# Mixture of experts: all three experts for every token, or only the two chosen ones for each batch

### Which function is being tuned?

```python
def _L1_ffn_ref(h, gate_w, gate_b, w1, b1, w2, b2):
    pre = einsum('bsd,edf->ebsf', h, w1) + b1[:, None, None, :]
    act = stack([tanh(pre[0]), gelu(pre[1]), silu(pre[2])])
    expert_out = einsum('ebsf,efd->ebsd', act, w2) + b2[:, None, None, :]
    vision_len = int(s * 0.3)
    text_strength = mean(abs(h[:, vision_len:, :]), axis=(1, 2), keepdims=True)
    vision_strength = mean(abs(h[:, :vision_len, :]), axis=(1, 2), keepdims=True)
    modality_ratio = broadcast_to(text_strength / (vision_strength + 1e-08), (b, s, 1))
    gate_scores = softmax(concatenate([h, modality_ratio], -1) @ gate_w + gate_b, axis=-1)
    top_val, top_idx = top_k(gate_scores, 2)
    top_val = top_val / (sum(top_val, axis=-1, keepdims=True) + 1e-08)
    for i in range(2):
        j = top_idx[:, 0, i]
        moe_out = moe_out + top_val[..., i:i + 1] * expert_out[j, batch_idx]
    return moe_out
...
x = x + _L1_xattn_ref(_layernorm(x), ctx_4096, ctx_4096, pos_BxS2, mask_BxSxS2_ik0, Wq, Wk, Wv, Wo)
x = x + _L1_ffn_ref(_layernorm(x), gate_w, gate_b, w1, b1, w2, b2)
```

### What does the change do?

The first four blocks' gate is computed in the last steps of the attention and the other four's beside the first units; VectorE finds the rank of each expert for each block's first token. The work is cut into 16 units: unit u below 8 is block u with its chosen expert of higher number, unit u from 8 on is block u - 8 with the lower one. ScalarE and TensorE read the chosen numbers into registers, eight loads for each half of the gate on each of the two engines, and use them as offsets. For each unit ScalarE copies the chosen first matrix, 128x2048, to a fixed place; the first product is one f32 product of 128 columns per chunk pair (16 of them) in place of split ones of 512 columns; VectorE adds the bias; ScalarE computes tanh and the later function (silu in units 0 to 7, gelu in 8 to 15) for every unit, each with a scale of 1 or 0; VectorE adds the two; high and low part follow, and a split second product with the chosen matrix (12 fp32r products). VectorE adds the result, scaled by the share of the token. The second biases are added on their own in units 4 to 11. Only the three second matrices are split; the first ones are loaded whole during the attention. The splitting of x is left out. The table of the next layer is loaded earlier.

```diff
+        m.load_matrix(sp, 0)
+        m.load_matrix(sp, 1)
+        sp.wait_ge(S["rotated"], 10 * G)
+        m.load_first(sp)
+        m.load_matrix(sp, 2)
...
+            if not project and b == 6:
+                for row in range(4):
+                    m.logits(pe, row)
...
+            if not project and b == 6:
+                m.means(pe, 0)
             if not project and b == NB - 1:
-                pe.wait_ge(S["v_copied"], G * NB)
-                m.first_product(pe, 0, [0])
+                m.first_rows(pe, 0)
...
-        m.first_product(pe, 0, [1])
+        m.first_product(pe, 0)
         output(G - 1, NB - 1, range(R))
-        pe.wait_ge(S["y_added"], G * NB - 1)
...
+            if not project and b == NB - 1:
+                m.expert = m.read_picked(nc.scalar, 0)
+                m.copy_first(act, 0, m.expert[m.unit(0)])
...
+            if not project and b == NB - 1:
+                m.gate_exp(act, 0)
...
+            if early and b == NB - 1:
+                m.ranks(dve, last, 0)
...
+            if early and b == NB - 1:
+                m.masks(dve, last, 0)
             if before(g, b):
                 add(*before(g, b), last if b else None)
+            if early and b == 6:
+                m.front(dve, last, 0)
...
+    def unit(u):
+        return (u, 1) if u < NB else (u - NB, 0)
...
+    def logits(self, pe, b):
+        k = self.k
+        if b == 0:
+            k.arrived(pe, "f1_gw")
+        if b == 4:
+            pe.wait_ge(self.S["picked"], 1)
+        pe.wait_ge(k.xt_copied, NB * 3 + max(b, 3) + 1)
+        for c in range(C):
+            k.nc.tensor.matmul(k.ps[:, self.GATE_BANK, 4 * (b % 4):4 * (b % 4) + 4],
+                               self.xT[:, c // 2, 0, c % 2, b * P:(b + 1) * P], self.gw[:, c, :], start=c == 0, stop=c == C - 1)
...
+    def first_rows(self, pe, q):
+        k = self.k
+        pe.wait_ge(self.S["asked"], 2 * q + 1)
+        k.nc.tensor.matmul(k.ps[:, self.GATE_BANK, self.ROW0], self.row0[:, :],
+                           self.logit[:, 4 * q:4 * q + 4, :].rearrange("p b e -> p (b e)"), start=True, stop=True)\
+            .then_inc(self.S["row_ready"], 1)
+    def read_picked(self, eng, q):
+        eng.wait_ge(self.S["picked"], q + 1)
+        return {(b, s): eng.value_load(self.chosen[0:1, b, s:s + 1], min_val=0, max_val=1 + s)
+                for s in (1, 0) for b in range(4 * q, 4 * q + 4)}
+    def gate_exp(self, act, q):
+        act.wait_ge(self.S["asked"], 2 * q + 2)
+        p = self.prob[:, 4 * q:4 * q + 4, :]
+        self.k.nc.scalar.activation(p, p, ACT.Exp).then_inc(self.S["exped"], 1)
...
+    def ranks(self, dve, link, q):
+        v, row, more = self.k.nc.vector, self.row, self.more
+        rank = self.rank[:, 4 * q:4 * q + 4, :]
+        dve.wait_ge(self.S["row_ready"], q + 1)
+        link(v.tensor_copy(row[:, :, :], self.k.ps[:, self.GATE_BANK, self.ROW0].rearrange("p (b e) -> p b e", e=self.NE)))
...
+        v.scalar_tensor_tensor(self.chosen[:, 4 * q:4 * q + 4, :], rank[:, :, 1:3], 2.0,
+                               self.code[:, :].unsqueeze(1).to_broadcast([P, self.NG, 2]), ALU.is_lt, ALU.mult)\
+         .then_inc(self.S["picked"], 1)
...
+    def copy_first(self, act, u, expert):
+        S, A = self.S, self.attention
+        if u == 0:
+            act.wait_ge(S["w1_loaded"], 16 * self.NE)
+            act.wait_ge(A["s_ready"], 8 * NB)
+        elif u == 1:
+            act.wait_ge(A["ot_ready"], 8 * NB)
+        else:
+            act.wait_ge(S["pre_ready"], u - 1)
+        self.k.nc.scalar.copy(self.w1_of[:, u % 2, :, :], self.w1[:, expert, :, :]).then_inc(S["w1_copied"], 1)
+    def first_product(self, pe, u):
+        b = self.unit(u)[0]
+        S, A, k = self.S, self.attention, self.k
+        if u == 0:
+            pe.wait_ge(A["exp_ready"], self.R * (8 * NB - 1))
+        elif u == 1:
+            pe.wait_ge(A["exp_ready"], self.R * 8 * NB)
+        elif u == 2:
+            pe.wait_ge(A["pt_copied"], 8 * NB)
+        else:
+            pe.wait_ge(S["mixed"], u - 2)
+        pe.wait_ge(k.xt_copied, NB * 3 + max(b, 3) + 1)
+        pe.wait_ge(S["w1_copied"], u + 1)
+        for f in range(C):
+            for c in range(C):
+                last = k.nc.tensor.matmul(k.ps[:, self.PRE_BANKS[u % 3], f * P:(f + 1) * P],
+                                          self.w1_of[:, u % 2, c, f * P:(f + 1) * P],
+                                          self.xT[:, c // 2, 0, c % 2, b * P:(b + 1) * P], start=c == 0, stop=c == C - 1)
+        last.then_inc(S["pre_ready"], 1)
+    def second_product(self, pe, u, expert):
+        S, A, k = self.S, self.attention, self.k
+        if u == 0:
+            pe.wait_ge(S["w_low"], self.NE)
+            pe.wait_ge(A["low_ready"], NB + 8 * NB)
+        elif u < 3:
+            pe.wait_ge(A["y_added"], 8 * NB - 2 + u)
+        else:
+            pe.wait_ge(S["added"], u - 2)
+        pe.wait_ge(S["act_low"], u + 1)
+        for f in range(C):
+            last = split_product(k.nc, k.ps[:, self.OUT_BANKS[u % 3], :], [self.act_T[:, u % 2, part, f, :] for part in (HI, LO)],
+                                 [self.w2[:, expert, part, f, :] for part in (HI, LO)], f == 0, f == C - 1)
+        last.then_inc(S["out_ready"], 1)
+    def bias(self, dve, u):
+        b, s = self.unit(u)
+        dve.wait_ge(self.S["pre_ready"], u + 1)
+        after_first(dve, self.S["act_low"], u - 1)
+        self.k.nc.vector.tensor_tensor(self.z[:, u % 2, :].rearrange("p (c t) -> p c t", c=C),
+                                       self.k.ps[:, self.PRE_BANKS[u % 3], :].rearrange("p (c t) -> p c t", c=C),
+                                       self.b1_of[:, b, s, :].unsqueeze(2).to_broadcast([P, C, P]), ALU.add)\
+            .then_inc(self.S["biased"], 1)
+    def activate(self, act, u):
+        b, s = self.unit(u)
+        z, sc = self.z[:, u % 2, :], self.k.nc.scalar
+        act.wait_ge(self.S["biased"], u + 1)
+        sc.activation(self.k.ps[:, self.PRE_BANKS[u % 3], :], z, ACT.Tanh, scale=self.low[:, b, s:s + 1])\
+          .then_inc(self.S["acted"], 1)
+        sc.activation(z, z, self.LATER[s], scale=self.pick[:, b, s:s + 1]).then_inc(self.S["acted"], 1)
+    def mix(self, dve, u):
+        z = self.z[:, u % 2, :]
+        dve.wait_ge(self.S["acted"], 2 * u + 2)
+        self.k.nc.vector.tensor_tensor(z, self.k.ps[:, self.PRE_BANKS[u % 3], :], z, ALU.add).then_inc(self.S["mixed"], 1)
+    def act_high(self, act, u):
+        act.wait_ge(self.S["mixed"], u + 1)
+        after_first(act, self.S["out_ready"], u - 1)
+        self.k.nc.scalar.copy(self.act_T[:, u % 2, HI, :, :].rearrange("p c t -> p (c t)"), self.z[:, u % 2, :])\
+            .then_inc(self.S["act_high"], 1)
+    def act_low(self, dve, u):
+        dve.wait_ge(self.S["act_high"], u + 1)
+        low_part(self.k.nc.vector, self.act_T[:, u % 2, LO, :, :].rearrange("p c t -> p (c t)"), self.z[:, u % 2, :],
+                 self.act_T[:, u % 2, HI, :, :].rearrange("p c t -> p (c t)")).then_inc(self.S["act_low"], 1)
+    def add_out(self, dve, u):
+        b, s = self.unit(u)
+        dve.wait_ge(self.S["out_ready"], u + 1)
+        self.k.nc.vector.scalar_tensor_tensor(self.k.x[:, b, :], self.k.ps[:, self.OUT_BANKS[u % 3], :],
+                                              self.share_of[:, b, s:s + 1], self.k.x[:, b, :], ALU.mult, ALU.add)\
+            .then_inc(self.S["added"], 1)
+        dve.wait_ge(self.S["added"], u + 1)
+    def add_b2(self, dve, link, b):
+        if b == 0:
+            self.k.arrived(dve, "f1_b2")
+        for e in range(self.NE):
+            link(self.k.nc.vector.scalar_tensor_tensor(self.k.x[:, b, :], self.b2[:, e, :], self.weight[:, b, e:e + 1],
+                                                       self.k.x[:, b, :], ALU.mult, ALU.add))
...
+        m.low_chunks(pool, 8, 12)
...
+        m.first_product(pe, 1)
+        m.turn_row(pe, 6)
+        m.turn_row(pe, 7)
+        m.logits(pe, 4)
+        m.logits(pe, 5)
+        m.first_product(pe, 2)
+        m.logits(pe, 6)
+        m.logits(pe, 7)
+        m.means(pe, 1)
+        expert = m.read_picked(nc.tensor, 0)
+        m.second_product(pe, 0, expert[m.unit(0)])
+        m.first_rows(pe, 1)
+        m.first_product(pe, 3)
+        m.second_product(pe, 1, expert[m.unit(1)])
+        for u in range(4, NU):
+            m.first_product(pe, u)
+            if u == 6:
+                expert.update(m.read_picked(nc.tensor, 1))
+            m.second_product(pe, u - 2, expert[m.unit(u - 2)])
+        for u in (NU - 2, NU - 1):
+            m.second_product(pe, u, expert[m.unit(u)])
...
+        expert = m.expert
+        m.activate(act, 0)
+        m.copy_first(act, 1, expert[m.unit(1)])
+        m.copy_row(act, 6)
+        m.act_high(act, 0)
+        m.copy_first(act, 2, expert[m.unit(2)])
+        m.row_norm(act, 6)
+        m.copy_row(act, 7)
+        m.row_norm(act, 7)
         m.high_part(act, 2)
+        for u in range(1, NU):
+            m.activate(act, u)
```

(101 more changed lines are left out.)

374 lines of the change are left out of this document (123 added, 251 removed).

### What does the profiler show before the change?

One profiled execution on the slowest core, in us unless ns is written; L12 is line 12 of the kernel. 1 busy time (PEld: TensorE's weight loads), 2 busy tenths in 40 slices (PEclk: granted clock), 3 DMA queues, 4 the chain that ended last, 5 costly groups with the idle time before them and its releaser, 6 DMA issues. The chain is left out here.

```text
span 1267.5 us, 17406 instructions
## 1 busy us (share of the span) xinstructions
PE 1171.1 (92%) x5816; PEld 847.1 (67%) x5816; DVE 896.4 (71%) x1561; ACT 417.9 (33%) x1122; POOL 492.8 (39%) x463
## 2 busy tenths in 40 slices
PE   5999698899999999999999999979999889998886
PEld 4876554677777777777777777756788645544553
DVE  5588655877776767777676777775663678858996
ACT  4351111133223233222322232354333054411554
POOL 3282524644443343344444433223120214364552
PEclk9999799999999999999999999999999999998999
DMA  6000510110101001110100110202110120000001
GB/s 242 1 1 2 206 52 26 50 34 26 34 26 42 25 25 38 28 33 25 41 25 25 33 33 13 82 20 96 69 67 1 54 76 1 1 0 1 1 2 67
DMA packets 23769, 51.34 MB, mean 41 GB/s; under 512 B 4321, under 2 KB 5346, under 8 KB 22306
## 3 DMA queue, kind: packets, MB, share of 16 engines
q1 hardware_dynamic: 23714, 50.63, 12.0%
HBM read 48.52 MB, written 2.10 MB: 40 GB/s over the span
## 5 line engine op out<-in xcount | busy, mean ns | idle before, releaser
L916 POOL TENSOR_TENSOR a_qT<-a_turned 128x512 f32<-128x512 f32 x64 | 81.5, 1273 | 270.4 <-DVE a_turned L1171 270.3
L1100 ACT ACTIVATE a_prob<-ps,a_bias 128x128 f32<-128x128 f32 x256 | 90.7, 366 | 172.4 <-DVE a_bias L1203 172.4
L45 PE MATMUL ps<-a_xT,a_wq 128*128 128x512 f32 x320 | 138.3, 432 | 4.3 <-issue 4.3
L47 PE MATMUL ps<-a_xT,a_wq 128*128 128x512 f32 x320 | 126.9, 397 | 0.0
L46 PE MATMUL ps<-a_xT,a_wq 128*128 128x512 f32 x320 | 126.4, 395 | 0.0
L1196 DVE COPY_PREDICATED ps<-a_mask,a_fill 128x512 f32<-128x512 int32 x64 | 71.6, 1119 | 66.4 <-issue 66.2
L45 PE MATMUL ps<-a_wo,a_oT 128*128 (+1 forms) x256 | 112.0, 438 | 2.8 <-issue 1.4
L47 PE MATMUL ps<-a_wo,a_oT 128*128 (+1 forms) x256 | 101.5, 397 | 0.0
L128 POOL TENSOR_SCALAR varpe<-meanvar 128x1 f32<-128x1 f32 x64 | 30.9, 482 | 181.6 <-DVE meanvar L123 181.6
L46 PE MATMUL ps<-a_wo,a_oT 128*128 (+1 forms) x256 | 100.4, 392 | 0.0
L1018 PEld LDWEIGHTS ps<-a_kT,a_qT 128*128 128x128 f32 x512 | 65.7, 191 | 42.0 <-issue 39.0
(11 more groups left out here) (328 smaller groups left out, 2777.0 us busy)
## 6 DMA issues: line engine op xcount, KB each, us to landing
a_piece<-in_a_wq SPq DMA_DIRECT2D x32, 256.0 KB, 2.6
a_piece<-in_a_wo SPq DMA_DIRECT2D x32, 256.0 KB, 3.0
ctxT<-in_ctxT SPq DMA_DIRECT2D x5, 1024.0 KB, 7.4
ctxT<-in_f_w SPq DMA_DIRECT2D x4, 1024.0 KB, 6.8
x<-in_x SPq DMA_DIRECT2D x8, 256.0 KB, 8.4
f_w<-in_f_w SPq DMA_DIRECT2D x2, 1024.0 KB, 6.8
a_wk<-in_a_wk SPq DMA_DIRECT2D x8, 256.0 KB, 2.6
a_wv<-in_a_wv SPq DMA_DIRECT2D x1, 2048.0 KB, 11.9
```

What stands on the lines that cost most here:

```text
L45: nc.tensor.matmul(out, weights[HI], moving[HI], start=first, stop=False)
L47: return nc.tensor.matmul(out, weights[LO], moving[HI], start=False, stop=last)
L916: nc.gpsimd.tensor_tensor(dst, turned[:, slot, 0, :], turned[:, slot, 1, :], ALU.add)\
L1100: nc.scalar.activation(prob[:, slot, h, :], bank[:, h * P:(h + 1) * P], ACT.Exp, bias=bias[:, slot, h:h + 1], scale=scale, accum_out=total ...
```

### How fast was the old version?

| what | value |
|---|---|
| median of 3 runs | 1269.78 us (1268.72 to 1273.0) |
| the profiled execution | 1269.31 us, span 1267.5 us |
| busy over the span | PE 92%, DVE 71%, ACT 33%, POOL 39% |
| last product of the attention before the mixture (PE) | starts at 863.80 us |
| last product of the mixture (PE, L47) | starts at 1003.06 us |
| next work on PE (next layer, L1707) | starts at 1006.81 us, after 3.36 us idle |
| one small operation of the gate (DVE, 128x8 f32) | 0.17 us, the next starts 0.20 to 0.21 us after it |
| rounding one weight matrix (ACT CAST, 128x2048) | 1.90 to 1.91 us |
| rounding one chunk of activations (ACT CAST, 128x512) | 0.62 us |
| low part of one chunk (DVE, 128x512) | 0.69 us where nothing disturbs it |
| loading a table of functions (ACT_TABLE_LOAD) | 1.28 us, twice in the mixture (894.85 and 940.96 us) |
| row statistics of one block (DVE, two operations) | 0.69 us and 0.18 us |

### Faster or slower?

The kernel now needs 0.61% more time.

The changed kernel takes 1278.92 us (median of 5 runs, 1275.55 to 1280.34) against 1269.78 us for the kernel before. The ratio is 1.0061, with a 95% interval of 1.004 to 1.0081: it is slower, by 9 us by the medians and 7.7 us by the ratio, where 1257 us and a faster kernel were forecast. The profiled execution took 1280.34 us, the slowest of the five.

What follows compares the result with a forecast made beforehand. The chain of VectorE and ScalarE was to replace TensorE as the bound: units 121 us, drain 5, attention delay about 2, so 128 against 139, and 2 less from tables; gain about 13 us, 1257 us (1243 to 1268).

Steps and rivals of the forecast that it cites:

- the delay at the end of the attention and the first four units: First gate delays the attention's end by about 2 us; unit 0 takes 8, units 1 and 2 6.4 each, unit 3 11.
- the reads, named as the way to a slower kernel: 16 register reads each on ScalarE and TensorE, at 1 us on the path, would add about 30 us: 1286 us.
- A chance of 0.09 for slower: Chance given to the changed kernel being slower by over 0.3%; faster by over 0.3% had 0.85.
- the pace of the units: In the mixture: TensorE 6.0 us a unit; units 4 to 11 7.4 us with bias additions, 8.3 in two with row statistics.
- VectorE as the new bound: In the mixture, the dependency chain of VectorE and ScalarE replaces TensorE as the bound; gain about 13 us.
- A side remark of the forecast: In the mixture, by TensorE alone some 35 us of 139 would go: units 96 us, gate about 4.
- Tables loaded earlier, 2 us: Tables that are loaded earlier save 2 us more, beyond the 128 us against 139.
- 4 us had been put for the whole gate: On TensorE the gate was to take about 4 us, beside 96 us for the 16 units.

### Why was the prediction wrong?

**The main cause.** The changed kernel is slower, by 9 us by the medians and 7.7 us by the ratio, because ScalarE reads the chosen experts into registers one at a time, and twice does so with all of TensorE waiting behind it. The instructions of a read take 442 ns (277 for the load, 147 for arithmetic on the register, 18 for a check of its range), and a read starts 0.57 us after the last. Eight of them add 4.1 us of idle time on ScalarE in the last step of the attention, and eight more take the 4.7 us between the choice for the other four blocks, at 911.4 us, and the copy of weights at 916.06 us. With all 32 reads replaced by constants and all waits kept, the kernel took 0.9956 of the time before instead of 1.0061; with TensorE's 16 reads alone replaced it stayed at 1.0056. The difference between these two, 1.0% or 12.7 us (9 to 16 by the intervals), is what ScalarE's 16 reads cost once TensorE's are gone: more than the loss, so that the kernel without any reads is 0.44%, 5.6 us, faster than the one before. It is also more than their 16 x 0.57 = 9.1 us, since TensorE falls from 2.4 to 1.2 GHz behind the gaps. In the traces, without any reads, TensorE's waits before units 0 and 4 shrink from 2.47 and 6.20 us to 0 and 1.54, 7.1 us together, and the first products behind them from 5.2 and 5.5 us to 3.6, another 3.5 us.

**The step that failed: the delay at the end of the attention and the first four units.** The forecast held that the first gate would delay the attention's end by about 2 us and that units 0 to 3 would then take 8 + 2 x 6.4 + 11 = 32 us, so that unit 4 would start about 61 us after the last score product. The attention's end came 10.8 us later than before, unit 4 started 43.7 us after it, and so 81.4 us after the last score product. Those 20 us are the whole miss, together with the 2 us below. They were forecast as busy time of VectorE plus a few reads, as if each engine met its inputs in time. Two things were missing:

- the reads, named as the way to a slower kernel, at 1 us each and 1286 us. A read held ScalarE for 0.57 us and cost 0.8 us of the kernel's time; those of TensorE cost nothing that can be told. Only half of the reads so counted, and still they turned the result. The sum itself had them in units 3 and 4 alone: of its 22 us for the two, 2 x 6.4 for the units, 28 x 0.2 for small operations and 1.9 for a copy leave about 2 us for reads, where 12.7 were measured. A chance of 0.09 for slower was too small for a path that no row bore on.
- the order of the queues. Unit 1's weight copy stood behind unit 0's activations on ScalarE, these behind unit 0's bias on VectorE, and that behind the attention's last addition, which waited for TensorE:

```profile
874.86 0.69 DVE L1206 TENSOR_TENSOR x<-x,ps 128x512 f32<-128x512 f32 x1 [6.71 <-PE ps L47]
...
876.41 0.66 DVE L1593 TENSOR_TENSOR f_z<-ps,f_b_of 128x512 f32<-128x512 f32 x1
```

Unit 0's product had ended at about 872 us, and its bias came at 876.41 us. For 6.9 us TensorE had no work that it was allowed to do; a table load of 1.28 us on ScalarE lies in this chain too. The rounding of the last second matrix stood at the end of the same queue, so that the first second product waited 3.5 us (TensorE's own eight reads end there too, at 899.6 us). With the copy, the rounding and one transposed row put earlier and everything else as in the change, the kernel took 1.0009 of the time before (0.9988 to 1.0031): 6.6 us less than the change. With this order and without reads or waits for the choice it took 0.9902, and unit 4 started 61.6 us after the last scores. That this is the 61 us of the forecast is in part luck: the attention's end was 6.3 us late where 2 were forecast, and unit 4 started 28.5 us after it where 32 were.

The kernel before had at this place work that depended on nothing new: the first chunks of the first expert's product over all tokens filled TensorE's waits in the attention's last step. The change took away that work and made the first copy, and so the first product, depend on the gate. The last scores lay 26.9 us ahead of the last attention product before, and 37.7 us after; with neither reads nor waits for the choice it was still 33.4 us. Part of this is the gate's first half. With it VectorE works off eight small operations before the low part that TensorE waits for, and eight more before the last probabilities, each 0.17 us and about 0.20 us apart:

```profile
849.39 0.15 DVE L1468 TENSOR_SCALAR f_one<-ps 128x4 f32<-128x4 f32 x1
...
851.64 0.68 DVE L57 TENSOR_TENSOR a_oT<-ps,a_oT 128x512 fp32r<-128x512 f32 x1
```

TensorE's wait there is 3.77 us, where it was 1.45 before, and the last probabilities are turned 22.1 us after the last scores instead of 19.0: 3.1 us, all ahead of the first read. The gate's share was not measured alone by a run.

**The clock.** Of TensorE's clock the forecast said nothing. In the kernel before, the granted clock was 1.00 throughout the mixture. In the changed one it was 0.82 on the mean between 864 and 918 us, and products behind a gap ran wholly or in part at the lower of its two levels (1.2 GHz): a unit's first product in 5.0 to 5.5 us instead of 3.5 to 3.6, at a granted clock of 0.63 to 0.71, and a second product in 5.2 instead of 2.9, at 0.50. With products added in the gaps before units 1 and 4, theirs took 3.81 us by the trace's durations instead of 5.15 and 5.74, at a granted clock of 1.00. The Trainium skill ("TensorE: Matmul & The Clock Gate", section "What's actually happening") says that "the default state is throttled, and activity releases the throttle"; the rows agree, for the added products gave nothing but activity. The time gained by them was 5.1 us in the trace and 0.17% by the ratios with overlapping intervals, so its size stays open.

**The step that held: the pace of the units.** TensorE's cost of a unit was put at 6.0 us and measured at 6.38 (16 f32 products of 128 columns in 3.5 us, 12 fp32r products of 512 columns in 2.9). VectorE's chain was put at 7.4 us a unit with the second biases and 8.3 with row statistics; it took 7.2 (934.16 to 941.38 us) and 8.0. From unit 4's first product to the last product of the mixture the forecast has 11 + 37 + 17 + 25 + 5 = 95 us, and the trace 94.9 (918.10 to 1012.99). That closeness is partly luck: the stretch holds 3.2 us of waiting for TensorE's reads and two products at the lower clock that no term has, and without any reads it took 91.7 us. VectorE as the new bound is shown by the kernel without TensorE's reads: it won 4.9 us on TensorE by unit 7 and had lost all but 0.5 us of it by unit 15, with waits of 0.6 to 2 us for the weight copies that stand behind VectorE's chain. A side remark of the forecast is off by its own terms: 16 units at 6.0 us and 4 us for the gate are 100 us against 139, so 39 us and not 35 would go by TensorE alone; the sum does not rest on it.

**Tables loaded earlier, 2 us.** They gained nothing. TensorE's idle time ahead of the next layer's first product was 3.36 us before and 3.20 us after, and no load ends it. It ends where all queues meet at the end of this part of the program, and the last to come is GpSimd's, behind the row statistics of VectorE. In the changed kernel:

```profile
L2613 DVEq DRAIN  x1: 222/222/222, 1015.0 to 1015.0; - x1
L2613 POOLq DRAIN  x1: 683/683/683, 1015.5 to 1015.5; - x1
...
L2613 PEldq EVENT_SEMAPHORE  x1: 51/51/51, 1016.3 to 1016.3; - x1
```

In the kernel before, GpSimd's DRAIN stands at 1005.6 us and the semaphore at 1006.5 us.

**The strongest rival of the main cause, the late choice.** If the gate's place itself were the cost, leaving out the waits for the choice would have gained beyond leaving out the reads. It did not: 0.9952 against 0.9956. In the trace a wait of 1.54 us went and a longer stretch at the lower clock came, so at most about 1.5 us belong to it in this order of the queues; the reads behind the choice are what is slow. The Trainium skill ("Runtime: NRT & Kernel Launch", section "Instruction fetch mechanics") gives TENSOR_LOAD as about 200 ns a register for its loads from HBM; for these from SBUF the trace has 277 ns on ScalarE and 301 on TensorE, and the arithmetic and check behind each, of which the page says nothing, add 165.

What stays open: how exactly the 12.7 us divide between waiting for the reads and the lower clock behind them, since the 7.1 and 3.5 us above come from one trace of each kernel; and whether a way of choosing that needs fewer reads ahead of the first copy would bring the real kernel below the time before, which was not tried.

### What carries over to other kernels?

A change that replaces work that depends on nothing by less work that depends on a decision must be costed at its start first: write down for each engine what stands ahead of the first dependent instruction in its queue, and not only the busy time per unit. A value read into a register holds up everything behind it in the queue of the engine that reads it, here 0.57 us a read, so place it where that engine waits anyway, and put copies and roundings whose inputs are ready ahead of those that wait for another engine. A saving on one engine in the middle of a pipeline is worth nothing where another engine's chain is the longer one: here 4.9 us won on TensorE shrank to 0.5 within eight units.

### What did the runs show of the hardware?

- A register read from SBUF is 277 ns on ScalarE and 301 ns on TensorE (up to 478), with 147 ns and 18 ns of register instructions behind each. Consecutive reads of one queue do not overlap: they start 0.57 us apart on ScalarE and 0.66 us on TensorE, so that eight took about 4.5 us on ScalarE and 5.3 us on TensorE.
- An f32 product with 128x128 weights and only 4 columns costs as much as one with 128 columns, 0.22 us: the first 16 such products of the gate took 3.49 us (839.84 to 843.33 us), with the weight loads beside them busy throughout (3.55 us). All 32 took 7.0 us, where 4 us had been put for the whole gate.
- Tanh needed no table of its own beside silu, gelu or exp: over 32 activations of the 16 units and two exponentials of the gate, ScalarE loaded a table four times, 1.28 us each, three of them ahead of silu or gelu and one ahead of the exponential.
- The length of a wait alone did not tell at which clock the next product ran: behind 1.99 us of idle time a first product took 5.44 us in the kernel without TensorE's reads and 3.81 us in the one without any.
